# Layer inputs and pair products turned through DRAM instead of by TensorE

## What was changed

Three copies of each chunk's embeddings, shifted by 0, 1 and 2 fields, are turned by one TensorE transpose (117 rows) and copied to SBUF by ScalarE. This is stored to a DRAM table, and one load reads seven shifted windows of it, 117 partitions by 7 tiles by 128, so that pairs lie on partitions. GpSimd multiplies them with the near copy in place, ScalarE rounds the high part, GpSimd subtracts for the low part. Layer 0 now has seven pairs of matmuls over 117 rows, and W0 is folded in that order with zeros where a pair is not used. The outputs of layers 0 and 1 go through ScalarE's ReLU, VectorE's transpose of 32x32 blocks and four stores that put the blocks in their places in DRAM; three loads bring them back turned, and they are split into high and low by ScalarE and GpSimd. TensorE's transposes of products and of hidden values are gone. The sums over positions move from VectorE to GpSimd, the products of chunk c+3 and layer 0 of chunk c+2 run in step c, and gathers are issued four to a step.

```diff
-        n_prod, n_stage, n_gath, n_x0 = 2 * NPAIR, 2 * 3 * 2 * O, 2 * F * D, NCH * FE
-        area = sb("area", [P, n_prod + n_stage + n_gath + n_x0])
-        at_gath, at_stage = n_prod, n_prod + n_gath
-        at_x0 = at_stage + n_stage
-        prod = area[:, 0:n_prod].rearrange("p (u n) -> p u n", u=2)
-        gath = area[:, at_gath:at_stage].rearrange("p (u f d) -> p u f d", u=2, d=D)
-        x0_all = area[:, at_x0:at_x0 + n_x0].rearrange("p (c f) -> p c f", f=FE)
...
-        w0 = sb("w0", [P, T0, 2, O], f32r)
-        w0_rest = sb("w0_rest", [RREST, O], f32r)
-        rest = sb("rest", [P, RREST], f32r)
-        restT = sb("restT", [RREST, P], f32r)
-        prodT_hi = sb("prodT_hi", [P, T0, P], f32r)
-        prodT_lo = sb("prodT_lo", [P, T0, P], f32r)
...
+        w0 = sb("w0", [P, NT, 2 * O], f32r)
+        p0_hi = sb("p0_hi", [P, NT, P], f32r)
+        p0_lo = sb("p0_lo", [P, NT, P], f32r)
+        x0w = sb("x0w", [P, 2, PR])
...
-        prodT_ps = pb("prodT_ps", [P, 8, P])
-        z0_ps = pb("z0_ps", [P, 512])
-        hT_ps = pb("hT_ps", [P, 4, P])
...
+            def store_x0t(i, u):
+                sp.wait_ge(near_done, i + 1)
+                fields = near[0:F, u, :].unsqueeze(1).to_broadcast([F, SH, P])
+                sp.dma_start(x0t_dram[i, 0:PR, :].rearrange("(j f) n -> f j n", j=SH), fields).then_inc(x0t_stored[u], 16)
+                sp.dma_start(x0t_dram[i, PR:XR, :], near[0:XR - PR, u, :]).then_inc(x0t_stored[u], 16)
+            def load_far(i, u):
+                sp.wait_ge(x0t_stored[u], uses(i, u, 32))
+                wait(sp, p0_lo_done, i - 1)
+                rows = x0t_dram[i, 2:2 + PR, :]
+                shifted = bass.AP(tensor=rows.tensor, offset=rows.offset, ap=[[P, PR], [SH * P, NT], [1, P]])
+                sp.dma_start(far[0:PR, u, :, :], shifted).then_inc(far_in[u], 16)
+            def store_turned(at, turn, u, s):
+                for q in range(4):
+                    to = zt_dram[at, :, :].rearrange("(k i) (q j) -> q i k j", i=32, j=32)[q]
+                    sp.dma_start(to, turn[32 * q:32 * q + 32, u, :].rearrange("p (k j) -> p k j", j=32)).then_inc(s, 16)
+            def store_z0t(i, u):
+                sp.wait_ge(z0_turned, i + 1)
+                store_turned(i, z0_turn, u, z0t_stored[u])
+            def store_z1t(i, u):
+                sp.wait_ge(z1_turned, i + 1)
+                store_turned(NCH + i, z1_turn, u, z1t_stored[u])
+            def read_h(n, u):
+                z = zt_dram[n, :, :]
+                sp.dma_start(h_raw[:, u, 0, :], z[0:GA, :]).then_inc(h_in[u], 16)
+                sp.dma_start(h_raw[0:GB, u, 1:3, :], z[GA:O, :].unsqueeze(1).to_broadcast([GB, 2, P])).then_inc(h_in[u], 16)
+                sp.dma_start(h_raw[GB:RS, u, 1:3, :], z[GA:O, :].rearrange("(s p) n -> p s n", s=2)).then_inc(h_in[u], 16)
+            def load_h(n, u):
+                wait(sp, hT_lo, 2 * (n - 1))
+                read_h(n, u)
+            def load_h1(i, u):
+                sp.wait_ge(z0t_stored[u], uses(i, u, 64))
+                read_h(i, u)
+            def ahead(c, u):
+                if not isinstance(c, int) or c >= 1:
+                    store_z1t(c - 1, 1 - u)
+                if has(c + 3):
+                    store_x0t(c + 3, 1 - u)
+                    load_far(c + 3, 1 - u)
+                if has(c + 2) and (not isinstance(c, int) or c >= -2):
+                    store_z0t(c + 2, u)
+                    load_h1(c + 2, u)
...
+            def take_chunk(i):
+                b, d = i // D, i % D
+                if d == 0:
+                    pool.wait_ge(gathered[b], 16 * F)
+                rows = gath[b % 2][:, :, d]
+                nc.gpsimd.tensor_copy(x0_all[:, i, 0:F], rows).then_inc(x0_row, 1)
+                nc.gpsimd.tensor_copy(x0_all[:, i, F:XE], rows[:, 0:XE - F]).then_inc(x0_row, 1)
+                pool.wait_ge(x0_row, 2 * i + 2)
+                wait(pool, xa_turned, i - 1)
+                row = x0_all[:, i, :]
+                window = bass.AP(tensor=row.tensor, offset=row.offset, ap=[list(row.ap[0]), [1, SH], [1, F]])
+                nc.gpsimd.tensor_copy(x0w[:, i % 2, :].rearrange("p (j f) -> p j f", f=F), window).then_inc(x0_window, 1)
+            def product(i):
+                pool.wait_ge(far_in[i % 2], uses(i, i % 2, 16))
+                pool.wait_ge(near_done, i + 1)
+                if i == 0:
+                    pool.wait_ge(w0_done, 1)
+                tiles = far[0:PR, i % 2, :, :]
+                nc.gpsimd.tensor_tensor(tiles, tiles, near[0:PR, i % 2, :].unsqueeze(1).to_broadcast([PR, NT, P]),
+                                        ALU.mult).then_inc(prod_done, 1)
+            def product_lo(i):
+                pool.wait_ge(p0_hi_done, i + 1)
+                nc.gpsimd.tensor_tensor(p0_lo[0:PR, :, :], far[0:PR, i % 2, :, :], p0_hi[0:PR, :, :].bitcast(f32),
+                                        ALU.subtract).then_inc(p0_lo_done, 1)
+            def hidden_lo(n, u):
+                pool.wait_ge(hT_hi, 3 * n + 3)
+                nc.gpsimd.tensor_tensor(hT[:, u, 1, :], h_raw[:, u, 0, :], hT[:, u, 0, :].bitcast(f32),
+                                        ALU.subtract).then_inc(hT_lo, 1)
+                nc.gpsimd.tensor_tensor(hT[0:RS, u, 3, :], h_raw[0:RS, u, 2, :], hT[0:RS, u, 3, :].bitcast(f32),
+                                        ALU.subtract).then_inc(hT_lo, 1)
+            def add_to_sums(b, layer, part, s, count):
+                to = top_x[:, b, layer * O:(layer + 1) * O]
+                wait(pool, s, count)
+                nc.gpsimd.tensor_tensor(to, to, part[:, 0:O], ALU.add).then_inc(s, 1)
+            def sum0(i):
+                pool.wait_ge(z0_relu, i + 1)
+                add_to_sums(i // D, 0, z0_pos, sums0, i)
...
+            per_chunk = 4
+            for c in range(-3, NCH - 1):
+                if c >= 0:
+                    hidden_lo(c + 1, (c + 1) % 2)
+                if c >= 1:
+                    sum12(1, c - 1, c - 1)
+                b, d = c // D + 1, c % D
+                if c >= 0 and b < NBLK:
+                    if b == 1 and d == 0:
+                        wait_split(pool, 0, NG - 1)
+                    if d == 0:
+                        wait(pool, x0_row, 2 * c)
                     for f in range(per_chunk * d, min(per_chunk * (d + 1), F)):
+                        gather(b, f)
+                if has(c + 3):
+                    product(c + 3)
+                if c >= -2 and has(c + 2):
+                    sum0(c + 2)
+                if has(c + 3):
+                    product_lo(c + 3)
+                if c == -1:
+                    hidden_lo(0, 0)
+                if has(c + 4) and c + 4 >= 2:
+                    take_chunk(c + 4)
...
+            def take_near(i, u):
+                act.wait_ge(xa_turned, i + 1)
+                wait(act, prod_done, i - 1)
+                if not isinstance(i, int) or i >= 2:
+                    act.wait_ge(x0t_stored[u], uses(i, u, 32) - 32)
+                nc.scalar.activation(near[0:PR, u, :], xa_ps[0:PR, 0:P], ACT.Copy).then_inc(near_done, 1)
+            def product_hi(i, u):
+                act.wait_ge(prod_done, i + 1)
+                wait(act, z0_mm, i)
+                nc.scalar.activation(p0_hi[0:PR, :, :], far[0:PR, u, :, :], ACT.Copy).then_inc(p0_hi_done, 1)
+            def relu0(i):
+                act.wait_ge(z0_summed, i + 1)
+                wait(act, z0_turned, i)
+                wait(act, sums0, i)
+                nc.scalar.activation(z0_pos[:, 0:O], z0_sum[:], ACT.Relu).then_inc(z0_relu, 1)
+            def relu12(n):
+                act.wait_ge(z_done, n + 1)
+                if isinstance(n, int):
+                    wait(act, z1_turned, min(n, NCH))
+                wait(act, sums12, n)
+                nc.scalar.activation(z1_pos[:, 0:O], z1_sum[:], ACT.Relu).then_inc(z1_relu, 1)
+            def hidden_hi(n, u):
+                act.wait_ge(h_in[u], uses(n, u, 48))
                 wait(act, y_done, hT_free(n))
+                nc.scalar.activation(hT[:, u, 0, :], h_raw[:, u, 0, :], ACT.Copy).then_inc(hT_hi, 1)
+                nc.scalar.activation(hT[0:RS, u, 2, :], h_raw[0:RS, u, 1, :], ACT.Copy).then_inc(hT_hi, 1)
+                nc.scalar.activation(hT[0:RS, u, 3, :], h_raw[0:RS, u, 2, :], ACT.Copy,
+                                     scale=is_lo_h[0:RS, :]).then_inc(hT_hi, 1)
...
+            def step1(c, u):
+                hidden_hi(c + 1, 1 - u)
+                if has(c + 3):
+                    take_near(c + 3, 1 - u)
+                if has(c + 2):
+                    relu0(c + 2)
+                if has(c + 3):
+                    product_hi(c + 3, 1 - u)
+                if not isinstance(c, int):
+                    act.wait_ge(z1_turned, c)
+                relu12(c)
...
+            take_near(0, 0)
+            product_hi(0, 0)
+            take_near(1, 1)
+            relu0(0)
+            product_hi(1, 1)
+            take_near(2, 0)
```

(208 more changed lines are left out.)

367 lines of the change are left out of this document (125 added, 242 removed).

## The computation

```python
B, F0, D = (256, 39, 16)            # the batch of this case is 512
x0 = h = x                          # (batch, field, d)
for W, b in ((W0, b0), (W1, b1), (W2, b2)):
    z = jnp.einsum('bfd,bgd,ofg->bod', x0, h, W) + b[None, :, None]
    h = jax.nn.relu(z)
    xs.append(h)
z = jnp.sum(jnp.concatenate(xs, axis=1), axis=2)
h = jnp.concatenate([z, dense_ctx], axis=1)
h = jnp.maximum(h @ W_top1 + b_top1, 0.0)
h = jnp.maximum(h @ W_top2 + b_top2, 0.0)
y = h @ W_top3
```

## Baseline

| what | value |
|---|---|
| median of three runs | 2644.54 us |
| profiled execution, span | 2640.4 us |
| PE busy / DVE busy / ACT busy / POOL busy | 97% / 79% / 10% / 12% of the span |
| PE, 300 to 700 us (layers 0 and 1) | 1961 matmuls recorded, 400.00 us busy; DVE 314.45 us; POOL 71.31 us |
| PE, 1600 to 2000 us (layer 2) | 1849 matmuls, 84 in a step: 22.0 steps of 18.2 us; DVE 334.59 us, 15.2 a step |
| longest wait of PE | 65.9 us, at the start; all others together about 13 us |
| DVE scaling of one field, 128x200 | 419 ns, 4736 times |
| POOL product, 128x780 | 1680 ns; POOL gather issue 958 ns (300 to 1300 us) |
| DVE subtraction of products, 128x768 | 947 ns |
| DMA, layer outputs to DRAM and back | 1.7 and 2.0 us from issue to landing, 100 KB |
| granted TensorE clock | full speed in all slices |

### Its profile

One profiled execution on the slowest core, in us unless ns is written; L12 is line 12 of the kernel. 1 busy time (PEld: TensorE's weight loads), 2 busy tenths in 40 slices (PEclk: granted clock), 3 DMA queues, 4 the chain that ended last, 5 costly groups with the idle time before them and its releaser, 6 DMA issues.

```text
span 2640.4 us, 43547 instructions
## 1 busy us (share of the span) xinstructions
PE 2559.6 (97%) x12112; PEld 2164.2 (82%) x12112; DVE 2096.0 (79%) x5885; ACT 276.7 (10%) x799; POOL 315.1 (12%) x265
## 2 busy tenths in 40 slices
PE   0999999999999999999998999999999999999999
PEld 0788888888888888888887888888888888888886
DVE  5677777777777777777778888888888888888884
ACT  4111111111111111111114100000000000000001
POOL 7322112221122211001005100000000000000000
PEclk9999999999999999999999999999999999999999
DMA  7000000000000000000005100000000000000000
GB/s 193 6 6 6 5 5 6 6 7 6 5 6 6 6 5 5 5 6 5 5 5 151 56 6 5 6 6 5 6 5 6 6 5 6 6 5 6 5 5 1
DMA packets 43578, 39.62 MB, mean 15 GB/s; under 512 B 7832, under 2 KB 42937, under 8 KB 43554
## 3 DMA queue, kind: packets, MB, share of 16 engines
q1 hardware_dynamic: 38561, 38.06, 5.2%
q0 software_dynamic: 4992, 1.29, 0.6%
HBM read 32.76 MB, written 6.56 MB: 15 GB/s over the span
## 4 chain that ended last, share of the span: by engine, by line
PE 96%; POOL 2%; DVE 1%; issue 1%; DMA 0%; ACT 0%; SPq 0%; DVEq 0%; ACTq 0%
PE y_ps L817 18%; PE y_ps L820 17%; PE y_ps L818 17%; PE y_ps L821 17%; PE y_ps L819 17%; PE z_ps L792 3%; PE hT_ps L772 2%; PE prodT_ps L772 2%; POOL area L417 2%; PE z_ps L793 1%; PE z_ps L794 1%; DVE w_st L322 0%; DVE acc L644 0%; PE prodT_ps L847 0%; PE y_ps L913 0%
## 5 line engine op out<-in xcount | busy, mean ns | idle before, releaser
L644 DVE SCALAR_TENSOR_TENSOR acc<-y_ps,x,acc 128x200 f32<-128x200 f32 x4736 | 1725.7, 419 | 420.4 <-PE y_ps L821 404.0
L817 PE MATMUL y_ps<-w_hi,hT 128*128 128x500 f32 (+1 forms) x2048 | 817.2, 399 | 7.9 <-DVE acc L644 7.1
L820 PE MATMUL y_ps<-w_st,hT 108*128 108x500 f32 (+1 forms) x2048 | 789.0, 385 | 0.0
L818 PE MATMUL y_ps<-w_hi,hT 128*128 128x500 f32 (+1 forms) x2048 | 786.5, 384 | 0.0
L819 PE MATMUL y_ps<-w_lo,hT 128*128 128x500 f32 (+1 forms) x2048 | 785.0, 383 | 0.0
L821 PE MATMUL y_ps<-w_st,hT 108*128 108x500 f32 (+1 forms) x2048 | 784.4, 383 | 0.0
L817 PEld LDWEIGHTS y_ps<-w_hi,hT 128*128 128x128 f32 x2048 | 385.2, 188 | 77.6 <-DVE acc L644 9.4
L821 PEld LDWEIGHTS y_ps<-w_st,hT 108*128 108x128 f32 x2048 | 390.0, 190 | 68.9
L819 PEld LDWEIGHTS y_ps<-w_lo,hT 128*128 128x128 f32 x2048 | 385.7, 188 | 72.1
L820 PEld LDWEIGHTS y_ps<-w_st,hT 108*128 108x128 f32 x2048 | 385.8, 188 | 69.9
L818 PEld LDWEIGHTS y_ps<-w_hi,hT 128*128 128x128 f32 x2048 | 390.7, 191 | 58.8
(11 more groups left out here) (80 smaller groups left out, 952.4 us busy)
## 6 DMA issues: line engine op xcount, KB each, us to landing
area<-w_dram SPq DMA_DIRECT2D x38, 225.0 KB
area<-w_dram SPq DMA_DIRECT2D x38, 200.0 KB
z_between_phases<-z_out SPq DMA_DIRECT2D x64, 100.0 KB, 1.7
z_in<-z_between_phases SPq DMA_DIRECT2D x64, 100.0 KB, 2.0
area<-w_dram SPq DMA_DIRECT2D x40, 112.5 KB
area<-tbl_dram,ids_sb POOLq DMA_INDIRECT x156, 2.4
area<-wt_dram SPq DMA_DIRECT2D x1, 1024.0 KB
area<-w_a_dram SPq DMA_DIRECT2D x1, 600.0 KB
```

The source lines that it names most:

```text
L644: nc.vector.scalar_tensor_tensor(out=to, in0=part, scalar=scale, in1=to if f else bias[:, layer, :], op0=ALU.mult, op1=ALU.add).then_inc(s ...
L817: nc.tensor.matmul(y, hT[:, u, 0, :], w_hi[:, cols], start=True, stop=False)
L818: nc.tensor.matmul(y, hT[:, u, 1, :], w_hi[:, cols], start=False, stop=False)
L820: nc.tensor.matmul(y, hT[0:RS, u, 2, :], w_st[0:RS, 0, cols], start=False, stop=False)
```

## A guess before measuring

TensorE, with matmuls busy 97% of the span, was taken to set the pace before and after. 2644.5 - 96 (steps) + 21 (start) + 1 (tail) = about 2570 us, range 2548 to 2608.

## On the chip

Run time went down by 3.2%.

The changed kernel takes 2558.2 us (2556.45 to 2559.26, four runs) against 2643.78 us before (four runs beside it): ratio 0.9675, 95% interval 0.9661 to 0.9688, 3.25% faster. The profiled execution spans 2555.5 us, 84.9 less than the 2640.4 before.

What follows compares the result with a forecast made beforehand.

Steps and rivals of the forecast that it cites:

- VectorE has room in the steps: VectorE, layer-2 step: 15.2 us busy in 18.2; loses its 0.95 us subtraction of products and gains two small turns.
- A layer-1 step: TensorE in layer 1: 1.05 us off each of 64 steps, 67 us.
- one transpose for seven: TensorE, layer-1 step: one transpose, 0.2 us with hand-over, replaces seven transposes of products taking about 0.8 us.
- The four of the hidden values: TensorE's four hidden-value transposes go: 0.36 us, 0.45 with the slower start behind them.
- the product layer stays level: First product layer, 2.12 us: gains a seventh matmul pair, 0.29 us, loses the short last matmul; about level.
- A layer-2 step: TensorE in layer 2: 0.45 us off each of 64 steps, 29 us.
- The number of steps: Savings counted on 64 layer-1 and 64 layer-2 steps, 96 us in all.
- The start: First gathered block to first main matmul: 13.6 us becomes about 35, +21 us, as nothing hides the chain.
- The links: Start chain: two DRAM round trips for chunk 0, GpSimd's slower products, ScalarE rounding chunk 2's products before chunk 0's hidden values.
- The tail: End of the kernel: its sum handed through ScalarE and GpSimd adds 1 us.
- the rival: Layer-1 steps: DRAM loop does not fit or GpSimd slows VectorE; 22.5 us for 20.2, about 2717 us; slower 0.07.
- the 409.5 KB reload: Stores and reloads through DRAM run two to three steps ahead, at about 2 us each.

## Review

### Why the prediction was right

The forecast was 2570 us for a measured 2558.2. The way and the main cause were right. The saving of a layer-1 step, the number of steps that give it, the start and the tail were mis-sized, and their errors partly cancel.

**Main cause: TensorE's own time.** The kernel is faster because TensorE no longer transposes products and hidden values: it has 832 matmuls fewer and is busy 106 us less. Before and after, TensorE is busy without a gap through both steps' main stretches, so matmuls taken out shorten the kernel one for one. With ten transposes of a constant put back on TensorE in each layer-1 step and four in each layer-2 step, into a PSUM bank that nothing reads, and all the rest left as changed, the kernel took 2653.8 us: 95.6 us of the gain gone, more than the whole net gain of 85.6. With 101 us of VectorE work put back instead, which brings VectorE to 16.4 us a layer-1 step (16.7 before) and 15.2 a layer-2 step (15.2 before), it took 2558.6 us, unchanged. That VectorE has room in the steps, as forecast, is thereby shown, and so is that its relief gains nothing measurable here.

**A layer-1 step: forecast 1.05 us saved, measured 1.295** (21.220 to 19.925). The forecast put one transpose for seven, 0.6 us saved; the six that are gone are worth 0.654 by the run that put them back. The four of the hidden values are worth 0.433 (0.45 forecast). The term that was wrong is "the product layer stays level". It got shorter: by 0.16 us read from start to start (2.22 to 2.06), by 0.21 if it takes all that the transposes leave of the 1.295. The old layer had six pairs of matmuls and a short last one, 36 rows by 200 columns, which was priced as less than it cost; the new one has seven pairs. One such short matmul added to the changed kernel costs 0.473 us a step, the same matmul over 117 rows 0.120. Against that stands the seventh pair of 0.29 us: 0.473 - 0.29 = 0.18 saved. In the trace the weight loads of the 36-row matmul and of the one after it start with their own matmul, while with 117 rows each starts under the matmul before. The Trainium skill, page "TensorE: Matmul & The Clock Gate", section "Step-by-step: what each phase is for", says that a weight load is pulled ahead of running matmuls when its row groups do not conflict or when it goes to the background weight buffer, and that its time depends on the columns and not on the rows. The trace agrees with the second (183 ns for 36 rows, 188 for 117). On the first it shows that the two loads were not pulled ahead; which of the conditions was missing there, no run here shows.

**A layer-2 step: forecast 0.45 us saved, measured 0.430** (18.197 to 17.767), all of it the four transposes.

**The number of steps.** The forecast took the saving off all 64 steps of each layer, 96 us. In the 61 layer-1 and 62 layer-2 steps on both sides of the change of weights it was 79.0 + 26.2 = 105.2 us; chunk 0's own step gave another 1.6, counted with the start below. The four chunks around the change of weights took 87.0 us against 86.7, although TensorE was busy 3.9 us less there (78.8 to 74.8 us): it stood 4.2 us longer, 10.3 us in all for VectorE (7.1 before). VectorE is busy 79 us of this passage in both kernels, with its sums and the splitting of the new weights. The forecast missed that TensorE does not set the pace in this passage alone. How much it really changed is open: in eight profiles, one of the kernel before, one of the changed kernel and one of each of its six variants, it took 86.7, 87.0 and 88.1 to 90.8 us.

**The start: forecast +21 us, measured +14.95 at chunk 0's sum** (+16.6 at the first main matmul, 77.53 to 94.09 us, less the 1.6 us by which chunk 0's own step, up to its sum, is shorter). The forecast counted from the first gathered block to the first main matmul, 13.6 us before and about 35 after. Measured are 94.09 - 60.00 = 34.1 us, so this chain was sized right; but the block itself was taken up 4.0 us earlier (60.00 against 63.97 us), which the forecast had not foreseen and no run here tests. In the trace before one gather issue took 5.5 us, in the trace after none over 1.7. The links were the right ones: two DRAM round trips, GpSimd's two passes of 2.1 us over each chunk's products, and chunk 2's products in front of chunk 0's hidden values. Taking chunk 0's hidden values first, on ScalarE and GpSimd, gained nothing: the first main matmul started at 86.24 us, but TensorE then waited 6.63 us for GpSimd's copies of chunk 3, and the kernel took 2557.7 us. What holds the start is the order on GpSimd and TensorE as much as that on ScalarE.

**The tail: forecast +1 us, measured +5.10.** The forecast saw the last sum's longer way through ScalarE and GpSimd, which cost nothing that shows. It missed that ScalarE now holds the last ReLU ahead of three copies that TensorE needs for the top network, so that TensorE stood for 3.16 us and then ran its first matmuls at a mean granted clock of 0.60, partly at the 1.2 GHz level. With the ReLU behind the copies the tail is 28.07 us again, as before, though the whole kernel took 2556.0 us, only 2.2 less.

**GpSimd: forecast about 10 us a layer-1 step, measured 8.8** (176.23 us in 400). Its products and subtractions cost 2.12 and 2.14 us, as assumed, and 332 us of its idle time is in front of the product, where it waits for the reload. The loop through DRAM fits in a step. Neither form of the rival occurred: the loop fits, and VectorE's scaling of one field took 420 ns beside the busier GpSimd (419 before). One size was off: the 409.5 KB reload took about 3.3 us from issue to the product, not 2.

The sum with what was measured: +14.95 - 79.01 + 0.27 - 26.21 + 5.10 = -84.9 us; the forecast had +21 - 96 + 1 = -74. The forecast had the savings 9 us too small and the start 6 us too dear, of which 4 us are the earlier first block, a piece of luck; a tail 4 us too cheap takes part of that back.

### What to carry to other kernels

Where one engine is busy without a gap and the others have room, price a change by that engine's instructions alone, start to start and up to the second instruction behind the group, so that late starts behind odd shapes are counted. Such savings hold only in the stretches where that engine sets the pace: count the start, the change of phases and the tail apart. When work moves to an engine with room, look in its fixed order for what now stands in front of an instruction that the bound engine waits for; in this kernel that cost 5 us at the tail for a ReLU of 0.37 us.

### What the runs showed of the hardware beyond what was expected

- A matmul of 36 rows among matmuls of 108 to 128 rows costs 0.473 us for 200 columns; one of 117 rows costs 0.120. The weight loads of it and of its successor do not overlap.
- GpSimd's passes with two inputs over 117x896 took 2.12 to 2.14 us; VectorE's subtraction over 128x896 from one constant read twice took 1.08. The scaling sums on VectorE stayed at 420 ns (419 before) though GpSimd was busy 8.8 us in each 19.9 us step.
- The change of weights took 86.7 us (before) and 87.0 to 90.8 us in the profiles of the changed kernel and its six variants, while the steps on both sides repeat within 0.002 us where nothing was added to them. Whether this passage is also what makes the runs of one kernel differ by 3 us was not tested.
- After the 6.63 us wait in the run with chunk 0's hidden values first, TensorE ran at a granted clock of 0.50 (94.4 to 98.4 us), the 1.2 GHz level, with main matmuls 0.41 us apart instead of 0.23. In the changed kernel itself the first main matmuls, after 7.7 us of waiting, are 0.41 us apart as well, although the granted clock reads 1.00 there (94.1 to 98.2 us); the first ones of the kernel before, after 0.75 us of waiting, are 0.42 us apart at a recorded 1.00 too (77.5 to 81 us). At the start the distance of the matmuls shows the slow stretch and the recorded clock does not always. The early start only moved that stretch behind the new wait.
